# GpSimd's second triangular inversion: other slice sizes, and other places between the pieces of the layer tail

## The chip, the cores and the metric

The kernel runs on one NeuronCore of a Trainium2 chip. The time is that of the device for one launch, in microseconds (us). Five engines work side by side, each through its own list of instructions in order, and wait for each other on semaphores: TensorE (PE, with its weight loads as PEld), VectorE (DVE), ScalarE (ACT), GpSimd (POOL) and SyncE (SP, which issues all DMAs).

## The reference

The input x is 8 sequences of 1024 rows of 256. It goes through two layers, each "half a feed-forward, attention, half a feed-forward", with a layer normalisation in front of every part:

```
x = x + 0.5 * L0_ffn(ln(x))      # silu-gated, weights int / 127
x = x + L0_attn(ln(x))           # gated delta rule, 16 heads, short convolution
x = x + 0.5 * L0_ffn(ln(x))
x = x + 0.5 * L1_ffn(ln(x))      # token shift: x + mu * (x - x_prev), relu squared
x = x + L1_attn(ln(x))           # rotary, causal softmax in blocks of 64
x = x + 0.5 * L1_ffn(ln(x))
```

The delta rule is a recurrence over time, S = a (S - b k (k S)) + k v with output S q, for each head. The kernel computes it in chunks of 64 rows: within a chunk the recurrence becomes a triangular system, so that each chunk and each pair of heads needs the inverse of a 64x64 unit triangular matrix.

## The kernel before

The 8192 rows are worked in 16 groups of 512 rows. A group is 8 chunks of 64 rows by 8 pairs of heads. For a group p the program runs the first feed-forward, the projections with their convolutions, `prepare` (decay masks and the triangular matrices AT), and then `recurrence`, the walk over the chunks c = 0 to 7 with the state S. The rest of the layers for the group before (second feed-forward, shift layer, block attention, shift layer) is called the tail. Each engine has the tail as a generator whose pieces end at `yield`; `recurrence` draws from it with `fill(n)`, n pieces at fixed places of each chunk, by the table `FILL = [(2, 2, 2)] * 5 + [(1, 1, 1)] * 3 + [(1, 0, 0)]` after 11 pieces ahead of chunk 0 (FILL_FIRST). The order of every engine's instructions is thus written out by hand; no scheduler changes it.

The inverses are made in two halves of 4 chunks. A 64x64 block is cut into 32x32 diagonal cells and the block under them. DMAs gather the 128 cells of a half, one to a partition, into M (in the tile WO). GpSimd inverts them by substitution, 30 steps j = 1 to 30, each a product and a sum over j x (31 - j) elements (`substitute`, lines 1049 to 1059; L1055 and L1058), then sets the diagonal and writes a transposed copy (`finish_cells`; L1062, L1064), which raises `sub_done`. SP then runs `spill` (L389, L390) and `scatter` (L397, L399), and TensorE and ScalarE make the off-diagonal blocks: `inverse_q` and `inverse_t`, for the second half on TensorE in chunks 3 and 4.

The first half is inverted in `prepare` and ahead of chunk 0. This case is about the second half, whose 30 steps stand in GpSimd's `recurrence` between the pieces of its tail. These pieces are:

- `rstd` (L971): the power -0.5 of a variance that the DVE has made, for a layer normalisation. GpSimd alone makes the powers. The two in the third slot of chunk 0 feed `normal` (L463) for the shift layer's second half of rows and the attention's first.
- `rotated` (L981): the sum of the two rotary products, second slot of chunk 1.
- `masked_keys` (L990): first and second slot of chunk 2.

Between the second and third slot stands, from chunk 1 on, the power over the mean squares of the chunk before (FR, L1137): it waits for `ms_ready`, which the DVE's `mean_square` (L888, L891) raises, and the DVE's `normalise` (L865) waits for it (`fr_ready`).

On the DVE, `recurrence` of chunk c runs `right_side` (L855), `fill`, `fill`, `s_update` (L873), `keys` (L881), `mean_square` of c - 1, `fill`, `normalise` of c - 1. Of its tail this case touches `mix` (L532 to L541), the shift layer's weighted differences of neighbouring rows: one subtraction (L537) and four multiply-adds (L541) whose tensor operands all lie in SBUF. TensorE's `shift` waits for it (`xr_ready`, `xk_ready`; the matmuls with WKR and WR), and the transposition of a normalised half (`transposed`, L1530, four transposes) waits for two `normal` instructions.

Of the kernel before, what the change touches and what calls it, by code (L numbers as in the profile page):

```python
# [23 lines left out]
SUB = 32  # L24
# [50 lines left out]
def bass_macaron(nc, x_in, w_gate, w_up, w_down, wq, wk, wv, wab, a_log, dt_bias, wo, conv_w,  # L75
                 w_qk, w_va, w_out, w_r, w_k, w_v, mu, consts, out):
    ctx = ExitStack()
    with ctx:
# [9 lines left out]
        def v3(ap, a):  # L88
            return ap.rearrange("p (a b) -> p a b", a=a)

        def over(ap, n, w):

            return ap.unsqueeze(1).broadcast_to([ap.shape[0], n, w])

        def each(ap, n, w):

            return ap.unsqueeze(2).broadcast_to([ap.shape[0], n, w])
# [867 lines left out]
        def _(pool):  # L965
# [84 lines left out]
            def substitute(first, last):  # L1050

                for j in range(first, last):
                    w = SUB - 1 - j
                    tmp = v3(TMP[:, 0:j * w], j)
                    q.tensor_tensor(out=tmp, in0=each(cells[:, 0:j, j], j, w), in1=over(cells[:, j, j + 1:SUB], j, w),  # L1055
                                    op=ALU.mult)
                    pool.drain()
                    q.tensor_tensor(out=cells[:, 0:j, j + 1:SUB], in0=cells[:, 0:j, j + 1:SUB], in1=tmp, op=ALU.add)  # L1058
                    pool.drain()

            def finish_cells():
                q.memset(M[:, 0:SUB * SUB:SUB + 1], 1.0)  # L1062
                pool.drain()
                q.tensor_copy(v3(TMP, SUB), M.rearrange("p (j i) -> p i j", j=SUB))  # L1064
                pool.drain().then_inc(sub_done, 1)
# [43 lines left out]
            def recurrence():  # L1109
                rest = tail()  # L1110

                def fill(n):
                    for _ in range(n):
                        next(rest)

                for k in range(FILL_FIRST):
                    fill(1)
                    if 1 <= k < 8:
                        substitute(15 + 2 * k, 17 + 2 * k)
                    if k == 7:  # L1120
                        finish_cells()
                pool.wait_ge(m_loaded, 16)
                pool.sem_inc(m_loaded, -16)
                for c in range(CHUNKS + 1):
                    fill(FILL[c][0])
                    if c < 3:
                        substitute(1 + 10 * c, 6 + 10 * c)
                    if c < CHUNKS:
                        fill(FILL[c][1])
                    if c < 3:  # L1130
                        substitute(6 + 10 * c, 11 + 10 * c)
                    if c == 2:
                        finish_cells()
                    if c >= 1:
                        pool.wait_ge(ms_ready, 1)
                        pool.sem_inc(ms_ready, -1)  # L1136
                        q.tensor_tensor(out=FR[:, :], in0=MS[:, :], in1=NHALF[:, :], op=ALU.pow).then_inc(fr_ready, 1)  # L1137
                    if c == CHUNKS:
                        fill(FILL[c][1])
                    fill(FILL[c][2])  # L1140
                for _ in rest:
                    pass
# [4 lines left out]
            with pool.Fori(0, B * GROUPS) as n:  # L1147
                for k in (0, 1, 0, 1):
                    rstd(k)
                for i in range(QK_TILES):  # L1150
                    pre, hist = PRE[i % 4], HIST[:, i * 3:i * 3 + 3]
                    pool.wait_ge(pre_ready, 1)
                    pool.sem_inc(pre_ready, -1)
                    q.tensor_copy(pre[:, 0:3], hist)
                    pool.drain()
                    q.tensor_copy(hist, pre[:, G:G + 3]).then_inc(halo_ready, 1)
                prepare()
                recurrence()
# [963 lines left out]
```

## Time and profile before

| | |
|---|---|
| three timed runs | 8726.12 us median (8711.05 to 8732.96) |
| the profiled execution | 8721.15 us, of which 8718.9 us is the span from first to last instruction |
| mean granted TensorE clock | 0.877 |
| PE busy | 7030.1 us, 81% |
| DVE busy | 4602.7 us, 53% |
| POOL busy | 2416.1 us, 28% |
| ACT busy | 2624.7 us, 30% |

The span divides into 16 groups of some 526 to 536 us. A share of busy time is an average over stages with different limits: within one chunk TensorE, the DVE and ScalarE hand work to each other in turn, and GpSimd with little work of its own stands in the middle of such a hand-over when it makes a power. So what counts is, for each place, which wait ends last there. The rows below are nearly all from one group, whose second inversion starts at 2394.45 us.

### The profile page before, as it was taken

The page shows a single profiled execution, that of the slowest core. Times are in us where ns is not written, and L with a number is a line of the kernel's source. Part 1 is how long each engine was busy: PE and PEld are TensorE (multiplying, and loading weights), DVE is VectorE, ACT ScalarE, POOL GpSimd, SP SyncE. Part 2 cuts the span into 40 slices and gives each one's busy share as a digit, 9 for nine tenths or more (in the row PEclk, how much of TensorE's full clock was granted, in tenths as well). Part 3 has the DMA queues.
Part 4 walks back from the last instruction along what each step waited for, and adds up shares of the span by engine and source line. Part 5 has one row for each costly group of instructions (what it writes and reads, how often), then busy time and mean ns, then how long its engine had stood idle before and what let it go on. Part 6 is the DMA issues. An engine that isn't in the chain of part 4 may idle for free. (4 is left out here: it accounts for less than half of the span.)

```text
span 8718.9 us, 157003 instructions
## 1 busy us (share of the span) xinstructions
PE 7030.1 (81%) x57416; PEld 5045.5 (58%) x57416; DVE 4602.7 (53%) x9955; ACT 2624.7 (30%) x5274; POOL 2416.1 (28%) x3681
## 2 busy tenths in 40 slices
PE   7788887877878788887888878878787887878886
PEld 4655646656565565655556465565655656556564
DVE  6445464554645536554464645546455464544643
ACT  3223242332423214242242422324233242321421
POOL 2314233041321413214132230423305132141321
PEclk9888888888988888888888888888888888888888
DMA  1100101001000100000000110010100100010000
GB/s 50 32 23 19 32 20 30 25 19 44 19 20 25 28 35 19 20 30 23 35 19 21 31 30 25 19 44 8 30 25 19 44 19 20 25 28 35 19 21 4
DMA packets 376002, 225.75 MB, mean 26 GB/s; under 512 B 336880, under 2 KB 353392, under 8 KB 366960
## 3 DMA queue, kind: packets, MB, share of 16 engines
q1 hardware_dynamic: 375152, 214.71, 8.3%
q8 instruction: 498, 8.16, 0.4%
q14 instruction: 352, 2.88, 0.1%
HBM read 155.95 MB, written 58.72 MB: 25 GB/s over the span
## 5 line engine op out<-in xcount | busy, mean ns | idle before, releaser
L770 DVE SCALAR_TENSOR_TENSOR PS<-SC,CW,PS 128x512 f32<-128x512 f32 x1536 | 1156.1, 754 | 220.9 <-DVEq L768 136.8
L1472 PE MATMUL PS<-CST,SC 128*128 128x128 f32 x2776 | 506.0, 327 | 546.7 <-PEq L1530 241.8
L971 POOL TENSOR_TENSOR RSTD<-VAR,NHALF 128x2 f32<-128x2 f32 x200 | 143.5, 718 | 2518.1 <-POOLq L970 2518.1
L1472 PEld LDWEIGHTS PS<-CST,SC 128*128 128x128 f32 x2776 | 371.2, 166 | 686.3 <-issue 673.4
L1469 PE MATMUL PS<-S,KQ 64*64 64x128 f32 x8192 | 749.1, 302 | 0.0
L1469 PE MATMUL PS<-SC 128*64 128x32 f32 (+1 forms) x2720 | 380.8, 363 | 316.2 <-PEq L1578 175.8
L1137 POOL TENSOR_TENSOR FR<-MS,NHALF 128x8 f32<-128x8 f32 x128 | 209.9, 1640 | 1333.0 <-POOLq L1136 1189.8
L1469 PEld LDWEIGHTS PS<-S,KQ 64*64 64x64 f32 x8192 | 538.2, 151 | 69.5 <-issue 66.8
L1469 PE MATMUL PS<-XT,WV 128*128 128x512 f32 x1024 | 544.0, 659 | 36.7 <-PEq L1774 36.7
L1469 PE MATMUL PS<-XT,WQK 128*128 128x512 f32 x1024 | 546.9, 671 | 0.0
L1058 POOL TENSOR_TENSOR WO<-WO 128x30 f32<-128x30 f32 (+14 forms) x960 | 502.1, 523 | 136.4
L1055 POOL TENSOR_TENSOR WO<-WO 128x30 f32<-128x30 f32 (+14 forms) x960 | 473.3, 493 | 136.3 <-issue 13.8
L1469 PE MATMUL PS<-WO,VO 128*128 128x256 f32 x2048 | 497.0, 405 | 13.9 <-PEq L1924 13.9
L1469 PE MATMUL PS<-WV,SC 64*64 64x128 f32 x8192 | 506.4, 274 | 0.0
L1469 PE MATMUL PS<-XT,WG 128*128 128x256 f32 (+1 forms) x1200 | 456.7, 508 | 58.3 <-PEq L1521 27.1
L1469 PEld LDWEIGHTS PS<-WV,SC 64*64 64x64 f32 x8192 | 456.3, 135 | 58.9 <-issue 57.0
L1469 PEld LDWEIGHTS PS<-WO,VO 128*128 128x128 f32 x2048 | 416.1, 205 | 82.8 <-issue 19.8
L1469 PEld LDWEIGHTS PS<-SC 128*64 128x64 f32 x2720 | 158.5, 169 | 499.7 <-issue 498.7
L1469 PE MATMUL PS<-SC,CST 128*128 128x512 f32 (+1 forms) x848 | 360.5, 531 | 100.7 <-PEq L1826 54.1
L1469 PE MATMUL PS<-WV,WQK 64*64 64x128 f32 x4096 | 434.4, 292 | 0.0
L990 POOL TENSOR_TENSOR SC<-SC,CST 128x512 f32<-128x512 f32 x272 | 292.7, 1102 | 481.2 <-POOLq L1025 428.4
L1469 PE MATMUL PS<-XT,WU 128*128 128x256 f32 (+1 forms) x1200 | 419.9, 474 | 0.0
(156 smaller groups left out, 12729.7 us busy)
## 6 DMA issues: line engine op xcount, KB each, us to landing
WV<-in_wv SPq DMA_DIRECT2D x16, 2048.0 KB, 11.6
WO<-in_wo SPq DMA_DIRECT2D x16, 2048.0 KB, 7.9
WQK<-in_wq SPq DMA_DIRECT2D x16, 1024.0 KB, 5.4
WQK<-in_wk SPq DMA_DIRECT2D x16, 1024.0 KB, 7.5
cells_in<-SC SPq DMA_DIRECT2D x128, 128.0 KB, 2.7
WO<-cells_in SPq DMA_DIRECT2D x32, 512.0 KB, 3.6
cells_out<-WO SPq DMA_DIRECT2D x32, 512.0 KB, 2.6
cells_nat<-WO SPq DMA_DIRECT2D x32, 512.0 KB, 3.6
```

The lines of the kernel that those rows point to most:

```text
L770: op = v.scalar_tensor_tensor(y, pre[:, j:j + G], CW[:, i * TAPS + j:i * TAPS + j + 1], y, ALU.mult, ALU.add)
L971: q.tensor_tensor(out=RSTD[:, 2 * k:2 * k + 2], in0=VAR[:, 2 * k:2 * k + 2], in1=NHALF[:, 0:2], op=ALU.pow).then_inc(rstd_ready, 1)
L990: q.tensor_tensor(out=v3(KM[:, n * G:n * G + G], HB), in0=over(KTT[:, at:at + BLK], HB, BLK), in1=each(cst("hmask"), HB, BLK), op=ALU.mult ...
L1055: q.tensor_tensor(out=tmp, in0=each(cells[:, 0:j, j], j, w), in1=over(cells[:, j, j + 1:SUB], j, w), op=ALU.mult)
L1058: q.tensor_tensor(out=cells[:, 0:j, j + 1:SUB], in0=cells[:, 0:j, j + 1:SUB], in1=tmp, op=ALU.add)
L1137: q.tensor_tensor(out=FR[:, :], in0=MS[:, :], in1=NHALF[:, :], op=ALU.pow).then_inc(fr_ready, 1)
L1469: return nc.tensor.matmul(out_, l, r, start=start, stop=stop)
L1472: return nc.tensor.matmul(out_, in_, ident, is_transpose=True, start=True, stop=True)
```

## The change

GpSimd's 30 substitution steps of the second half are cut differently and put earlier. Before: six slices of five steps, two in each of chunks 0, 1 and 2 (after the first and after the second slot), with the closing after the last one. After: steps 1 to 12 and 13 to 24 in chunk 0, after its first and second slot, and steps 25 to 30 with the closing in chunk 1 after its first slot; none in chunk 2. In both kernels the same instructions run on every engine, and only GpSimd's order differs.

```diff
                 for c in range(CHUNKS + 1):
                     fill(FILL[c][0])
-                    if c < 3:
-                        substitute(1 + 10 * c, 6 + 10 * c)
+                    if c < 2:
+                        substitute((1, 25)[c], (13, SUB - 1)[c])
+                    if c == 1:
+                        finish_cells()
                     if c < CHUNKS:
                         fill(FILL[c][1])
-                    if c < 3:
-                        substitute(6 + 10 * c, 11 + 10 * c)
-                    if c == 2:
-                        finish_cells()
+                    if c == 0:
+                        substitute(13, 25)
                     if c >= 1:
                         pool.wait_ge(ms_ready, 1)
```

On GpSimd in chunk 0, around the two `rstd` of the third slot (L971). In the kernel before, step 10 stands ahead of them and step 11 behind:

```order
L1055 TENSOR_TENSOR WO<-WO 128x210
L1058 TENSOR_TENSOR WO<-WO 128x10x21
L971 TENSOR_TENSOR RSTD<-VAR,NHALF 128x2 x2
L1055 TENSOR_TENSOR WO<-WO 128x220
L1058 TENSOR_TENSOR WO<-WO 128x11x20
```

The same place in the changed kernel, where steps 23 and 24 stand ahead and steps 25 and 26 behind:

```order
L1055 TENSOR_TENSOR WO<-WO 128x184
L1058 TENSOR_TENSOR WO<-WO 128x23x8
L1055 TENSOR_TENSOR WO<-WO 128x168
L1058 TENSOR_TENSOR WO<-WO 128x24x7
L971 TENSOR_TENSOR RSTD<-VAR,NHALF 128x2 x2
L1055 TENSOR_TENSOR WO<-WO 128x150
L1058 TENSOR_TENSOR WO<-WO 128x25x6
```

So 14 steps more stand ahead of the two powers.

On GpSimd in chunk 1 and the start of chunk 2, around the power FR (L1137), in the kernel before (`rotated` is L981, `masked_keys` L990):

```order
L981 TENSOR_TENSOR SC<-SC 128x512 x2
L1055 TENSOR_TENSOR WO<-WO 128x240
L1058 TENSOR_TENSOR WO<-WO 128x16x15
L1055 TENSOR_TENSOR WO<-WO 128x238
L1058 TENSOR_TENSOR WO<-WO 128x17x14
L1055 TENSOR_TENSOR WO<-WO 128x234
L1058 TENSOR_TENSOR WO<-WO 128x18x13
L1055 TENSOR_TENSOR WO<-WO 128x228
L1058 TENSOR_TENSOR WO<-WO 128x19x12
L1055 TENSOR_TENSOR WO<-WO 128x220
L1058 TENSOR_TENSOR WO<-WO 128x20x11
L1137 TENSOR_TENSOR FR<-MS,NHALF 128x8
```

And in the changed kernel:

```order
L1058 TENSOR_TENSOR WO<-WO 128x30
L1062 MEMSET WO 128x32
L1064 COPY WO<-WO 128x1024
L981 TENSOR_TENSOR SC<-SC 128x512 x2
L1137 TENSOR_TENSOR FR<-MS,NHALF 128x8
L971 TENSOR_TENSOR RSTD<-VAR,NHALF 128x2
L990 TENSOR_TENSOR SC<-SC,CST 128x512 x8
```

The five steps between `rotated` and FR are gone, the whole inversion and its closing stand ahead of `rotated`, and the eight products of `masked_keys` in chunk 2 follow each other without steps between them.

## Rows read from the trace of the kernel before

**Rows 1.** Timeline of POOL, chunk 1: start, duration, line, operation, operands, [idle before].
```profile
2469.56 0.61 POOL L1055 TENSOR_TENSOR WO<-WO 128x240 f32<-128x240 f32 x1
...
2476.76 0.62 POOL L1058 TENSOR_TENSOR WO<-WO 128x220 f32<-128x220 f32 x1
2477.61 1.65 POOL L1137 TENSOR_TENSOR FR<-MS,NHALF 128x8 f32<-128x8 f32 x1 [0.24 <-POOLq L970]
```
**Rows 2.** Timeline of the DVE, chunk 1, same columns.
```profile
2472.39 0.17 DVE L891 SCALAR_TENSOR_TENSOR MS<-MS,ST 128x8 f32<-128x8 f32 x1
...
2473.55 1.06 DVE L551 SCALAR_TENSOR_TENSOR XB<-SC,XB 128x512 f32<-128x512 f32 x1
...
2475.98 1.29 DVE L579 TENSOR_TENSOR SC<-PS,CST 128x512 f32<-128x512 f32 x2
2479.41 1.29 DVE L865 TENSOR_TENSOR WV<-PS,FR 128x512 f32<-128x512 f32 x2 [2.14 <-DVEq L864]
2480.61 2.15 DVE L855 SCALAR_TENSOR_TENSOR WV<-PS,NBG,VO 128x128 f32<-128x128 f32 x8
2482.68 0.72 DVE L463 TENSOR_SCALAR SC<-XB,MVR,RSTD 128x256 f32<-128x256 f32 x2
```
**Rows 3.** Groups of the DVE by line, whole span: count, busy us, mean ns, idle before.
```profile
L865 DVE TENSOR_TENSOR WV<-PS,FR 128x512 f32<-128x512 f32 x256 | 164.7, 684 | 157.6 <-DVEq L864 157.6
```
**Rows 4.** Timeline of PE, chunk 1.
```profile
2483.55 2.79 PE L1472 MATMUL PS<-CST,SC 128*128 128x128 f32 x12 [5.55 <-PEq L1530]
```
**Rows 5.** One line's instructions, L551: duration min/median/max in ns.
```profile
L551 DVE SCALAR_TENSOR_TENSOR XB<-SC,XB x68: 691/692/1074, 317.0 to 8715.7; 128x512 f32<-128x512 f32 x68
```
**Rows 6.** Timeline of POOL, the slices of chunks 0, 1 and 2, first and last rows.
```profile
2394.45 0.24 POOL L1055 TENSOR_TENSOR WO<-WO 128x30 f32<-128x30 f32 x1 [0.51 <-POOLq L1123]
...
2405.23 0.58 POOL L1058 TENSOR_TENSOR WO<-WO 128x210 f32<-128x210 f32 x1
2443.04 0.71 POOL L971 TENSOR_TENSOR RSTD<-VAR,NHALF 128x2 f32<-128x2 f32 x1 [37.23 <-POOLq L970]
...
2446.55 0.57 POOL L1055 TENSOR_TENSOR WO<-WO 128x220 f32<-128x220 f32 x1
...
2453.85 0.69 POOL L1058 TENSOR_TENSOR WO<-WO 128x240 f32<-128x240 f32 x1
...
2491.29 0.57 POOL L1055 TENSOR_TENSOR WO<-WO 128x210 f32<-128x210 f32 x1
...
2497.13 0.48 POOL L1055 TENSOR_TENSOR WO<-WO 128x150 f32<-128x150 f32 x1
```
**Rows 7.** Timeline of the DVE: `mix` in chunk 0, then in chunk 1.
```profile
2425.27 1.67 DVE L541 SCALAR_TENSOR_TENSOR SC<-SC,MU,XT 128x256 f32<-128x256 f32 x4
...
2451.77 3.06 DVE L541 SCALAR_TENSOR_TENSOR SC<-SC,MU,XT 128x256 f32<-128x256 f32 x4
```
**Rows 8.** Timeline of POOL and of the DVE in an earlier group: slice start, `mix`.
```profile
793.49 0.24 POOL L1055 TENSOR_TENSOR WO<-WO 128x30 f32<-128x30 f32 x1 [0.51 <-POOLq L1123]
...
826.20 1.67 DVE L541 SCALAR_TENSOR_TENSOR SC<-SC,MU,XT 128x256 f32<-128x256 f32 x4
```
**Rows 9.** Timeline of PE: the two `shift` stages of chunks 0 and 1.
```profile
2427.24 3.44 PE L1469 MATMUL PS<-SC,WKR 128*128 128x256 f32 x8 [4.81 <-PEq L1521]
...
2457.36 1.99 PE L1469 MATMUL PS<-SC,WKR 128*128 128x256 f32 x8
```
**Rows 10.** Timeline of POOL, chunk 2: the closing of the inversion.
```profile
2503.91 0.47 POOL L1055 TENSOR_TENSOR WO<-WO 128x130 f32<-128x130 f32 x1
...
2509.35 1.98 POOL L1064 COPY WO<-WO 128x1024 f32<-128x1024 f32 x1
```
**Rows 11.** Timeline of PE, chunk 3: `inverse_q` of the second half.
```profile
2525.64 1.25 PE L1469 MATMUL PS<-WO,SC 32*32 32x32 f32 x64
```
**Rows 12.** Windows: stretch, length, busy of PE PEld DVE ACT POOL, granted clock, DMA share.
```profile
2478.00:2483.55 5.55, 0.00 (x0) 0.03 (x1) 4.00 (x12) 0.00 (x0) 1.92 (x2) 0.81 0.00 0
2483.55:2491.34 7.79, 5.66 (x16) 2.97 (x17) 0.00 (x0) 1.79 (x3) 4.06 (x5) 0.50 0.01 3
```

## The prediction

> **What bounds the kernel now.** I read the timelines of GpSimd, the DVE and TensorE over the same stretch of one group, chunks 0 to 3, and asked at each move which wait ended last there. Whole-span shares say little here: GpSimd is busy 28% and could hold the 30 steps anywhere, so only the places count where somebody waits for GpSimd.
>
> There is one such place in the kernel before. In chunk 1 the DVE has raised `ms_ready` with its instruction at 2472.39 (0.17 us), but GpSimd is inside steps 16 to 20 and makes the power FR only at 2477.61 [rows 1, 2]. The DVE comes free at 2475.98 + 1.29 = 2477.27 and sits until 2479.41: an idle of 2.14 us, then `normalise`, `right_side` and the two `normal` follow with no pause [rows 2]. TensorE has run dry meanwhile and waits 5.55 us for these `normal` [rows 4]. So the chain through this place is GpSimd's slice, FR, three DVE stages, TensorE. The 16 groups show this wait alike, 2.12 to 2.14 us; together 34.2 us of the 157.6 us that the DVE idles ahead of L865 [rows 3].
>
> The other places have slack. The powers of chunk 0's third slot start at 2443.04, after GpSimd has been idle for 37.23 us [rows 6]; there GpSimd waits for the DVE. `inverse_q` of the second half runs at 2525.64 without a wait ahead of it [rows 11], so the scatter of the cells is in time already and an earlier closing is worth nothing by itself.
>
> **The change, part by part.** *Removed from in front of FR (chunk 1, after `rotated`).* With the five steps gone, GpSimd is free when `ms_ready` comes: FR starts about 2472.7, takes 1.65 us [rows 1], ends about 2474.4, before the DVE is free at 2477.27. The 2.14 us go. A second term comes with it: L551, `values`, took 1.06 us under these steps [rows 2], where its minimum and median are 0.69 us [rows 5]; it lies in the uninterrupted DVE run up to `normalise`, so 0.37 us more. Gain 2.14 + 0.37 = 2.51 us a group, 40.2 us in 16. What is late next there is the DVE's own run, and TensorE's wait of 5.55 us falls to about 3.0 us.
>
> *Removed from chunk 2.* Ten steps and the closing leave; no engine waited for them (GpSimd's waits there end on TensorE and the DVE). Taken at nothing.
>
> *Added in chunk 0.* Steps 1 to 24 now run on from the slice's start. Their length is in the rows: steps 1 to 10, 2394.45 to 2405.81, 11.5 us with the last drain; 11 to 15, 2446.55 to 2454.54, 8.0 us; 16 to 20, 2469.56 to 2477.38, 7.8 us; 21 to 24, 2491.29 to 2497.13, 5.8 us [rows 1, 6]. Sum 33.1 us, so GpSimd is done at about 2427.6. Queued behind are the two powers, which can't start before 2443.04: 15 us of cover. If the cover went, each us would be paid on the chain DVE `normal`, TensorE.
>
> But GpSimd's steps now lie beside the DVE's `mix` of chunk 0, and that is on the path: TensorE stands idle 4.81 us and starts `shift` at 2427.24, 0.3 us after the last L541 ends at 2425.27 + 1.67 = 2426.94 [rows 7, 9]. The same four instructions took 3.06 us in chunk 1, where steps 13 to 15 ran beside them, against 1.67 us without [rows 7]: 1.39 us dearer. That row is my price. In the group at 2394 all of `mix` lies inside the 33.1 us. GpSimd's instructions there are those of steps 22 to 24, between the 0.69 us of step 15 and the 0.48 us of step 25 [rows 6], so between 0.69 and 0.48 of the price: 1.39 to 0.97, I take 1.2 us. In the group at 793 the L541 start 32.7 us after the slice's start [rows 8], when GpSimd has 0.4 us left; with the subtraction (L537) ahead of them, which can also meet a step, 0 to 1.0 us, I take 0.6. Of the 16 groups 7 are of the first kind and 9 of the second: 7 x 1.2 + 9 x 0.6 = 13.8 us. Everything after it is uninterrupted TensorE work and a DVE run, so I let it count in full.
>
> Beside this row stands a rule of the Trainium skill (SBUF — State Buffer, "Who interferes with whom") that speaks against the change: a DVE instruction with two SBUF inputs and a GpSimd instruction that reads SBUF exclude each other, each for its whole length. That the four got dearer agrees with it; that they paid 0.35 us each beside instructions of 0.6 to 0.7 us is less than a whole one. What the rule makes of the sum if taken at its full length is a rival below.
>
> *Added in chunk 1 ahead of `rotated`.* Steps 25 to 30 and the closing: 1.1 + (2509.35 - 2503.91) + 1.98 = 8.5 us [rows 10], from 2446.55 to 2455.1, and `rotated` ends only at 2469.56, where step 16 starts in the kernel before [rows 1]: over 10 us of cover. The DVE's `mix` of chunk 1 lies beside them as it lay beside steps 13 to 15. The trace before shows no two-SBUF DVE instruction against the copy L1064; it could hold the last L541 for its whole 1.98 us. `mix` ends at 2451.77 + 3.06 = 2454.83 and TensorE, which is busy, starts that `shift` at 2457.36 without a wait [rows 7, 9]: 2.5 us cover even that, and shorter steps could make it cheaper. I take 0; the bounds are 0 and, with the cover gone, 2 us a group.
>
> *Moved with it.* `sub_done` comes some 56 us earlier, so SP's second `spill` and `scatter` (eight DMAs) run at about 2455 to 2463 instead of behind 2511.33 [rows 10]. Their order on SP's queue is unchanged, and the next in it waits for `a_done` far later. No cost.
>
> *Sum.* -40.2 + 13.8 = -26.4 us. On the profiled execution's 8721.15 us that is 8694.8. This execution lies 5 us under the median of the runs shown, 8726.12, and inside their 8711 to 8733; I state 8695.
>
> **The rivals.**
> *Half of it lost to TensorE's clock.* From 2483.55 to 2491.34 the granted clock is 0.50, the lower of its two levels (1.2 GHz), behind an idle of 5.55 us; from the 5.55 us themselves the mean is 0.81 [rows 12]. If that stretch ends at the same moment whenever the work begins, the 2.51 us are worked through at half speed and are worth 1.25: -20.1 + 13.8 = -6 us, 8715. For it: the clock falls before the work begins already. Against: the fall need not stay where it is when the idle is shorter and moved. No change that can be measured.
>
> *More than the wait.* An idle of 3.0 instead of 5.55 us may let the clock stay up. TensorE's 5.66 us of work in that stretch [rows 12] would take 2.8 us less, up to 45 us in all; in half the groups 22 us: -26 - 22 = -48, 8673. For it: the shorter the idle, the less reason to fall. Against: the 4.81 us do not; the eight matmuls behind them take 3.44 us, and 1.99 at the other level [rows 9].
>
> *`mix` of chunk 0 waits for whole GpSimd instructions, in every group.* Four L541, each behind one instruction of 0.5 us, pay 2.0 us: -40.2 + 16 x 2.0 = -8 us, 8713. For it: GpSimd's instructions follow each other with hardly a gap there. Against: the row of 1.39 us beside longer ones, and that GpSimd is nearly through when `mix` starts in 9 groups. By the page named above this is what the lock would do.
>
> *Slower: `mix` of chunk 0 pays more than FR gives back.* Five DVE instructions, each held by one GpSimd instruction of at most 0.69 us, are 3.45 us; TensorE's idle of 4.81 us grows to 8, and a further stretch at the lower level costs 1.45 us for each eight matmuls of `shift` [rows 9], two such 2.9 us. 3.45 + 2.9 - 2.51 = +3.8 us a group, +61 us, 8782. It decides from 2.51 us a group on, and measurably from 2.51 + 26/16 = 4.1 us. Against it: the same instructions paid 1.39 us beside longer steps.
>
> *That the change doesn't do what it says* would need FR to wait for something else. `ms_ready` is raised 4.9 us before the slice ends, and only the DVE's work stands ahead of `normalise`; I give it no chance of its own.
>
> **How the numbers follow.** A change of under 0.3%, 26 us, can't be told from none by these measurements. Forecast 0.50, with an own range of 8680 to 8712; since its centre lies on that bound, I split it 0.32 faster and 0.18 same (the clock's rows leave more to win at FR than to lose at `mix`, as the latter already starts at the lower level). Half lost 0.17 and whole instructions 0.09, both same. More 0.13, faster. Slower 0.11. So faster 0.45, same 0.44, slower 0.11. The range runs from the deeper case, 8668, to a little beyond no change, 8732, where either of the two same cases meets a `mix` dearer by 1 us; the slower case is mostly outside.
>
> **What the profile after would show.** Right: no idle ahead of L865 in chunk 1 and FR some 3 us before `normalise`; L551 at 0.69 us there; TensorE's wait ahead of the 12 transposes near 3 us; L541 of chunk 0 at 2 to 2.9 us in the early kind of group and TensorE's wait there 5.4 to 6 us; the copy L1064 near 2455 with `shift` of chunk 1 still without a wait; GpSimd's two powers of chunk 0 still waiting for the DVE. Wrong: a wait of the DVE or TensorE for those powers or for `rotated`; the L541 of chunk 1 so late that `shift` waits; the idle ahead of the transposes unchanged, which would mean that another wait ends there; or the granted clock lower over chunks 0 to 2 than before, which would eat the sum.

## The result, and the profile after

Four runs of the changed kernel gave 8665.17 us (8660.23 to 8675.11), against 8724.94 us (8711.05 to 8732.96) for the kernel before: ratio 0.9937, 95% interval 0.9925 to 0.9949. The medians lie 60 us apart; by the ratio the changed kernel is 0.63% faster. The forecast was faster by 26 us, 8695 us, within 8668 to 8732: the way was right and the size less than half. The median lies 3 us under the range; by the ratio, 0.9937 x 8726 = 8671, it is just inside.

The first lines of the page after: the span, and each engine's busy us with its instructions.

```profile
span 8658.4 us, 157003 instructions
...
PE 6994.8 (81%) x57416; PEld 5012.8 (58%) x57416; DVE 4580.6 (53%) x9955; ACT 2626.2 (30%) x5274; POOL 2423.3 (28%) x3681
```

The same 57416 matmuls as before take 6994.8 instead of 7030.1 us, and what is left of the span, TensorE's idle time, is 1663.6 instead of 1688.8 us. Of the 60.5 us by which the span got shorter, 25 are idle time and 35 are matmuls that ran faster: TensorE's clock. The forecast had reckoned with the first kind alone. The second kind does not come in every execution. The fourth experiment below ran the same kernel again, and its profile is of the slowest of its five runs (8692.08 us, span 8690.0):

```profile
PE 7029.0 (81%) x57416; PEld 5039.2 (58%) x57416; DVE 4582.2 (53%) x9955; ACT 2626.9 (30%) x5274; POOL 2422.4 (28%) x3681
```

Its idle time, 1661.0 us, is that of the first profile, but its matmuls take hardly less than before.

GpSimd in chunk 1 after (the group whose second inversion starts at 2371 us), columns as in [rows 1].

```profile
2448.51 1.27 POOL L981 TENSOR_TENSOR SC<-SC 128x512 f32<-128x512 f32 x1 [0.44 <-POOLq L979]
2452.91 1.65 POOL L1137 TENSOR_TENSOR FR<-MS,NHALF 128x8 f32<-128x8 f32 x1 [3.13 <-POOLq L1136]
```

FR now waits 3.13 us for the DVE instead of the other way round. The DVE in the same stretch, answering to [rows 2]:

```profile
2452.56 0.17 DVE L891 SCALAR_TENSOR_TENSOR MS<-MS,ST 128x8 f32<-128x8 f32 x1
...
2453.73 0.69 DVE L551 SCALAR_TENSOR_TENSOR XB<-SC,XB 128x512 f32<-128x512 f32 x1
...
2455.79 1.33 DVE L579 TENSOR_TENSOR SC<-PS,CST 128x512 f32<-128x512 f32 x2
2457.03 1.28 DVE L865 TENSOR_TENSOR WV<-PS,FR 128x512 f32<-128x512 f32 x2
```

The idle of 2.14 us ahead of L865 is gone and L551 is back at 0.69 us. Over the whole span the DVE's idle ahead of L865 went from 157.6 us [rows 3] to 123.6, by 34.0 us, which is 16 times 2.13:

```profile
L865 DVE TENSOR_TENSOR WV<-PS,FR 128x512 f32<-128x512 f32 x256 | 164.6, 684 | 123.6 <-DVEq L864 123.6
```

TensorE after: `shift` of chunk 0, `shift` of chunk 1, and the 12 transposes, answering to [rows 4, 9].

```profile
2406.18 3.75 PE L1469 MATMUL PS<-SC,WKR 128*128 128x256 f32 x8 [4.93 <-PEq L1521]
...
2437.53 1.99 PE L1469 MATMUL PS<-SC,WKR 128*128 128x256 f32 x8
...
2461.17 2.13 PE L1472 MATMUL PS<-CST,SC 128*128 128x128 f32 x12 [3.00 <-PEq L1530]
```

The wait ahead of the 12 transposes is 3.00 us in all 16 groups, the wait for `mix` of chunk 0 4.93 to 5.76 us instead of 4.81, and `shift` of chunk 1 has no wait, as before. `mix` on the DVE in chunks 0 and 1 of this group, against [rows 7]:

```profile
2404.14 1.75 DVE L541 SCALAR_TENSOR_TENSOR SC<-SC,MU,XT 128x256 f32<-128x256 f32 x4
...
2431.71 1.68 DVE L541 SCALAR_TENSOR_TENSOR SC<-SC,MU,XT 128x256 f32<-128x256 f32 x4
```

The clock behind the 12 transposes, windows as in [rows 12]: the stretch before them, the stretch at the lower level, and the one behind that.

```profile
2455.40:2461.17 5.77, 2.77 (x37) 2.17 (x36) 5.55 (x17) 0.00 (x0) 0.70 (x1) 1.00 0.00 0
...
2461.87:2468.70 6.83, 4.65 (x14) 1.96 (x13) 0.12 (x1) 1.69 (x3) 4.05 (x4) 0.50 0.01 4
2468.70:2492.59 23.89, 18.34 (x256) 13.50 (x254) 14.96 (x31) 6.59 (x12) 5.78 (x5) 1.00 0.00 1
```

In the kernel before the clock was already down in the last part of the wait (mean 0.81) and stayed down through the next 7.79 us [rows 12], 10.2 us in all. In this group it is now up through the whole wait and falls for 6.8 us: one fall, but a shorter one.

The table gives the mean length in us of the stages of a group, worked out from the start times of the named instructions in the two timelines.

| stage, from ... to ... | before | after | 16 groups |
|---|---|---|---|
| `inverse_q` of the first half to `shift` of chunk 0 | 29.68 | 30.42 | +12 |
| to `shift` of chunk 1 | 30.70 | 30.90 | +3 |
| to the 12 transposes | 26.19 | 23.64 | -41 |
| to `inverse_q` of the second half | 42.18 | 41.64 | -9 |
| to FR of the last chunk | 148.33 | 146.87 | -23 |
| to the next group's `inverse_q` | 253.52 | 253.52 | 0 |

The third row is the step at FR, the first holds the price at `mix`. Nothing was foreseen in the fifth: chunks 3 to 7, where GpSimd's order is the same in both kernels. TensorE is granted the lower level there for 20.5 us a group before and 17.3 us after (summed over the granted clock of these stretches), while its idle time in the stage stays at 21.9 us: the stage got shorter by its clock alone. In the fourth experiment's profile the first five rows are 30.37, 31.07, 23.65, 41.76 and 147.84 us, with 19.4 us at the lower level in the fifth. The step at FR and the price at `mix` come again; the 23 us in chunks 3 to 7 are 8 there.

### The profile page after: what moved, and what is told of

It is laid out like the page before. It is cut to its first block and busy times, and to the rows that moved or that the text cites. A ratio compares the mean times of both kernels' runs of the same rounds, so it can differ in the third digit from the quotient of the medians.

```text
span 8658.4 us, 157003 instructions
## 1 busy us (share of the span) xinstructions
PE 6994.8 (81%) x57416; PEld 5012.8 (58%) x57416; DVE 4580.6 (53%) x9955; ACT 2626.2 (30%) x5274; POOL 2423.3 (28%) x3681
## 5 line engine op out<-in xcount | busy, mean ns | idle before, releaser
L971 POOL TENSOR_TENSOR RSTD<-VAR,NHALF 128x2 f32<-128x2 f32 x200 | 143.7, 719 | 2189.2 <-POOLq L970 2189.2
L1137 POOL TENSOR_TENSOR FR<-MS,NHALF 128x8 f32<-128x8 f32 x128 | 209.9, 1640 | 1496.6 <-POOLq L1136 1239.9
L1058 POOL TENSOR_TENSOR WO<-WO 128x30 f32<-128x30 f32 (+14 forms) x960 | 502.7, 524 | 136.4
L1055 POOL TENSOR_TENSOR WO<-WO 128x30 f32<-128x30 f32 (+14 forms) x960 | 474.1, 494 | 143.6 <-issue 13.8
L990 POOL TENSOR_TENSOR SC<-SC,CST 128x512 f32<-128x512 f32 x272 | 293.0, 1104 | 587.0 <-POOLq L1025 421.8
L1469 PEld LDWEIGHTS PS<-SC 128*64 128x64 f32 x2720 | 157.6, 168 | 500.7 <-issue 499.6
```

The source lines that it names most:

```text
L971: q.tensor_tensor(out=RSTD[:, 2 * k:2 * k + 2], in0=VAR[:, 2 * k:2 * k + 2], in1=NHALF[:, 0:2], op=ALU.pow).then_inc(rstd_ready, 1)
L990: q.tensor_tensor(out=v3(KM[:, n * G:n * G + G], HB), in0=over(KTT[:, at:at + BLK], HB, BLK), in1=each(cst("hmask"), HB, BLK), op=ALU.mult ...
L1469: return nc.tensor.matmul(out_, l, r, start=start, stop=stop)
```

## The experiments

Theory A: the waits give 40 us and cost some 10 at `mix`, and the rest of the 60 us is TensorE's clock. Theory B: the rest is something else that the change does, such as the earlier closing and scatter, or GpSimd's absence from chunk 2. Each ratio is to runs of the kernel before on the same chip.

**First: only FR is freed.** The kernel before, with steps 16 to 20 behind the third slot of chunk 1.

```diff
-                    if c < 3:
+                    if c < 3 and c != 1:
                         substitute(6 + 10 * c, 11 + 10 * c)
...
                     fill(FILL[c][2])
+                    if c == 1:
+                        substitute(16, 21)
```

> The kernel before with one edit: steps 16 to 20 stand behind the third slot of chunk 1, so behind FR, and nothing else moves. Theory A (the gain is the DVE's wait for FR, and the rest is TensorE's clock following from it): the idle ahead of L865 in chunk 1 goes from 2.13 us to 0 and TensorE's wait ahead of the 12 transposes from 5.55 to 3.0 us; 'mix' of chunk 0 stays at 1.67 us and TensorE's wait there at 4.81 us. 40 us come from the wait; with a clock term like the changed kernel's (some 30 us) 8655 to 8690, so as fast as the changed kernel or up to 15 us faster. Theory B (a good part of the gain comes from the earlier closing and scatter, or from GpSimd leaving chunk 2): less than half of the changed kernel's gain, 8695 or more.

8637.64 us, ratio 0.9899 (0.9884 to 0.9914): 88 us faster, more than the changed kernel, and 17 us under the range that A gave. The idle ahead of L865 in chunk 1 is 0, `mix` and TensorE's 4.81 us in chunk 0 are untouched, and TensorE's wait ahead of the transposes is 3.3 us. The stage up to the transposes takes 23.99 us, 2.2 less, which is 35 us; the stage from the second half's `inverse_q` to the last FR takes 145.64 instead of 148.33, 43 us. Over the span the DVE's idle ahead of L865 is 34.1 us less than in [rows 3]:

```profile
L865 DVE TENSOR_TENSOR WV<-PS,FR 128x512 f32<-128x512 f32 x256 | 164.6, 684 | 123.5 <-DVEq L864 123.5
```

Neither the earlier closing nor an empty chunk 2, theory B's two candidates, is needed for the gain.

**Second: FR is late again.** The changed kernel, with steps 25 to 30 and the closing behind `rotated`.

```diff
-                    if c < 2:
-                        substitute((1, 25)[c], (13, SUB - 1)[c])
-                    if c == 1:
-                        finish_cells()
+                    if c < 1:
+                        substitute(1, 13)
                     if c < CHUNKS:
                         fill(FILL[c][1])
                     if c == 0:
                         substitute(13, 25)
+                    if c == 1:
+                        substitute(25, SUB - 1)
+                        finish_cells()
```

> The changed kernel with steps 25 to 30 and the closing moved from the first to the second slot of chunk 1, so in front of FR again: 8.5 us of GpSimd work there instead of the 7.8 us of before. Everything else is as in the changed kernel: the two long slices in chunk 0, nothing in chunk 2, the scatter 33 us earlier than before. Theory A: the DVE's idle ahead of L865 is back at 2.1 + 0.7 = 2.8 us, TensorE's wait near 6 us, 'mix' of chunk 0 dear as in the changed kernel (+0.65 us a group): 16 x (0.7 + 0.65) = 22 us slower than before, about 8745 (8725 to 8760 with the clock). Theory B: half of the gain or more stays, 8695 or less.

8739.35 us, ratio 1.0015 (1.0005 to 1.0024): all of the gain is gone, and a little is lost, as A has it. The DVE's idle ahead of L865 grows by 24.2 us over before [rows 3], 1.5 us a group instead of the 0.7 expected, and TensorE's wait ahead of the transposes is 6.73 us:

```profile
L865 DVE TENSOR_TENSOR WV<-PS,FR 128x512 f32<-128x512 f32 x256 | 164.8, 685 | 181.8 <-DVEq L864 181.8
```

This kernel keeps GpSimd out of chunk 2 and closes the inversion earlier than the kernel before, and is slower than it. So neither of theory B's candidates gives the gain; the place in front of FR decides.

**Third: nothing beside `mix` of chunk 0.** The changed kernel with slices of 12, 7 and 11 steps.

```diff
-                        substitute((1, 25)[c], (13, SUB - 1)[c])
+                        substitute((1, 20)[c], (13, SUB - 1)[c])
...
-                        substitute(13, 25)
+                        substitute(13, 20)
```

> The changed kernel with slices of 12, 7 and 11 steps: GpSimd is through with chunk 0 about 26 us after the slice's start, before 'mix' begins. Theory A: L541 of chunk 0 at 1.67 us and TensorE's wait there back at 4.81 us, which saves the 0.65 us a group that the changed kernel pays there, 10 us in all, 8655 (8640 to 8665). 'mix' of chunk 1 runs beside steps 22 to 26 and becomes about 1 us dearer, hidden behind TensorE. Rival: the price at 'mix' is absorbed by TensorE's clock, and the time is that of the changed kernel within 5 us.

**Fourth: the changed kernel once more**, beside the first three.

> The changed kernel once more, beside the others on the same chip: 8665 by all theories.

The third gave 8662.93 us (8649.88 to 8669.29), ratio 0.9920 (0.9906 to 0.9934); the fourth 8679.36 us (8662.27 to 8692.08), ratio 0.9939 (0.9925 to 0.9953). In the third TensorE's wait for `mix` is back at 4.81 us and L541 of chunk 0 at 1.67 us in every group, while L541 of chunk 1 takes 2.56 us, hidden: the price at `mix` is what the trace says. But the five runs of the changed kernel spread over 30 us and overlap with those of the third, so 16 us between the medians are not told from none. Twice measured, the changed kernel stands at 0.9937 and 0.9939, its median 60 and 47 us under that of the kernel before.

**Fifth to seventh: matmuls in TensorE's waits, too many of them.** A filler is a matmul whose result is overwritten; it needs no data that isn't there.

```diff
+                def warm(ps, n):
+                    for _ in range(n):
+                        mm(ps, ident, WG[:, 0:G])
...
                     ps, h = claim(name), int(name[1])
+                    warm(ps, {"x1a": 10, "x1s": 0}.get(name, 0))
                     pe.wait_ge(txn_ready, 2)
```

> The kernel before with ten matmuls more on TensorE (ident by 512 columns of WG into the bank that the transposes overwrite afterwards; 4.6 us at the upper clock level by the 0.46 us of such a matmul) in its 5.55 us wait ahead of the 12 transposes of chunk 1; their result is overwritten. GpSimd's order is that of before. Theory A says that beside the wait itself TensorE's clock counts, which falls in such waits: with the wait filled, the granted clock stays at the upper level behind it, the 12 transposes take about 1.9 instead of 2.79 us and the stretch up to the next long wait gets 2 to 3 us shorter, with the DVE's 2.13 us idle unchanged: 8675 to 8695. Rival: the clock's share is only noise of this comparison and filling a wait brings nothing: 8725 or more.

> The changed kernel with five such matmuls (2.3 us) in what is left of that wait, 3.0 us. Theory A: the clock stays up behind it, 1 to 2.5 us less a group: 8625 to 8660. Rival: nothing, 8665 to 8680.

> Slices of 12, 7 and 11 steps, with such matmuls in four waits of TensorE: eight ahead of 'shift' of chunk 0, eight ahead of the transposes of the second half in chunk 1, five ahead of the 12 transposes, eight ahead of the third product of the softmax weights in chunk 2. Theory A: in these four stretches the lower level is granted for some 27 us a group, TensorE busy for four fifths of it; at the upper level that work takes 11 us less: 8663 - 16 x 11 = 8490 (8450 to 8560). Rival: 8650 or more.

8760.90 us, ratio 1.0048 (1.0035 to 1.0062); 8667.89, 0.9938 (0.9925 to 0.9952); 8627.47, 0.9889 (0.9874 to 0.9904): misses, by an error of size of mine. In the fifth:

```profile
2477.65 8.85 PE L1469 MATMUL PS<-WG,CST 128*128 128x512 f32 x20
2486.34 1.47 PE L1472 MATMUL PS<-CST,SC 128*128 128x128 f32 x12
```

Ten fillers are 20 records of 0.44 us: a matmul written once stands twice in the trace, and I had counted a record as a whole one. They made the stage up to the transposes 3.1 us longer. The clock held, and the 12 transposes took 1.47 instead of 2.79 us, but that is less than the overrun. The sixth came out as its rival had it; the seventh, 8627.47, lies under its rival's 8650 and far from the 8490 of theory A.

**Eighth: a smaller dose.** The kernel before with step 20 alone behind the third slot of chunk 1.

```diff
-                        substitute(6 + 10 * c, 11 + 10 * c)
+                        substitute(6 + 10 * c, (11, 20, 31)[c])
...
                     fill(FILL[c][2])
+                    if c == 1:
+                        substitute(20, 21)
```

> The kernel before with only step 20 behind the third slot of chunk 1: steps 16 to 19 stay in front of FR, which comes 1.5 us earlier. Theory A: the DVE's idle ahead of L865 is 2.13 - 1.5 = 0.6 us, TensorE's wait 4.0 us; by the wait alone 8726 - 16 x 1.5 = 8702, and with a clock term that need not grow in step with the wait 8665 to 8705. Rival (only the wait counts, no clock): 8702 within 5 us, three fifths of the first experiment's 40 us and nothing beyond.

8644.32 us (8640.44 to 8649.48), ratio 0.9915 (0.9901 to 0.9928): 73 us faster by a step of 1.5 us, 21 us under the range that A gave, and not the rival's 8702. The wait did what was forecast (idle of 0.65 us ahead of L865, 4.08 us ahead of the transposes, the stage up to them 24.71 us, 1.5 shorter: 24 us).

```profile
2452.58 2.79 PE L1474 MATMUL PS<-CST,SC 128*128 128x128 f32 x12 [4.08 <-PEq L1532]
```

The other 49 us are not wait. 46 of them lie in the stage from `inverse_q` to the last FR, 145.45 us, where the lower level is granted for 13.7 us a group instead of 20.5. TensorE's idle time in that stage is 21.9 us a group before and 22.0 here, and its matmuls take 126.5 and 123.5 us, so it is the clock. And the time doesn't follow the wait in proportion: 0.65 us of wait and none (the first experiment) differ by 14 us by their ratios, 2.13 and 0.65 by 73.

**Ninth to eleventh: the clock kept up in all three.** Fillers of the right size in four waits of chunks 0 to 2, in the kernel before, the changed kernel and the first experiment's (in the last two 3 instead of 5 ahead of the 12 transposes, `x1a`).

```diff
+                    warm(ps, {"x1a": 5, "x1s": 5}.get(name, 0))
                     pe.wait_ge(txn_ready, 2)
...
+                    ps = claim(f"k{h}{'su'[n]}")
+                    if h == 0 and n == 0:
+                        warm(ps, 5)
                     pe.wait_ge(xr_ready, 1)
...
-                    ps = claim(f"k{h}{'su'[n]}")
...
                     ps = claim(f"av{h}{i}")
+                    if h == 0 and i == 2:
+                        warm(ps, 5)
                     pe.wait_ge(pt_ready, 1)
```

> The kernel before with filler matmuls in four waits of TensorE, sized by the 0.88 us that one took in the fifth to seventh experiments: five each ahead of 'shift' of chunk 0, of the second half's transposes in chunk 1, of the 12 transposes, and of the third product of the softmax weights (4.4 us in waits of 4.7 to 5.5 us). Their results are overwritten. GpSimd's order is that of before. With the clock kept up through chunks 0 to 3 the lower level's 29 us a group there go, some 10 us of time: 8725 - 16 x 10 = 8565 (8510 to 8610). This is the base for the next two.

> The changed kernel with the same fillers (three ahead of the 12 transposes, whose wait is 3.0 us here). Theory A, by which the change's 60 us are 41 us of wait less 10 us at 'mix' and the other 30 us TensorE's clock: with the clock up in both, this kernel lies 30 us under the one above (20 to 40). Rival (the 30 us are something else that the change saves, such as GpSimd's absence from chunk 2): 55 to 65 us under it.

> The first experiment's kernel (only steps 16 to 20 moved behind FR) with the same fillers. Theory A: its 88 us were 35 us of wait (its stretch up to the 12 transposes was 2.2 us shorter) and 53 us of clock: 35 us under the ninth experiment's kernel (25 to 45). Rival: 80 us or more.

On one chip: 8560.83 us (8556.39 to 8565.79), 8538.12 (8533.90 to 8539.96) and 8530.41 (8520.25 to 8540.11); the ratios to the kernel before are 0.9820 (0.9807 to 0.9834), 0.9793 (0.9780 to 0.9807) and 0.9786 (0.9770 to 0.9801). With the clock mostly up in chunks 0 to 2 the change is worth 23 us instead of 60, and the first experiment's 30 instead of 88, as theory A has it and its rival has not. The mean granted clock of the ninth and tenth is 0.910 and 0.906, against 0.877 and 0.882 without fillers. From the first half's `inverse_q` to the second half's the lower level is granted for 19.4, 19.8 and 19.1 us a group in the three, against 47.7 in the kernel before; in chunks 3 to 7, where nothing is filled, for 13.0, 14.9 and 14.3.

The waits that GpSimd causes are still there in the ninth: the DVE's idle of 2.13 us ahead of L865 is unchanged. The stage up to the 12 transposes takes 26.19, 23.70 and 24.02 us in the three, so 40 and 35 us less, and the stage up to `shift` of chunk 0 takes 11 us more in the tenth, the price at `mix`. That is about what the 23 and 30 us are.

**Twelfth: what the others point to.** Slices of 12, 7 and 11, fillers in seven waits, and GpSimd's last `masked_keys` of the second half ahead of an FR.

```diff
                     masked_keys(2)
+                    if h == 1:
+                        masked_keys(3)
                     yield
-                    masked_keys(3)
+                    if h == 0:
+                        masked_keys(3)
...
                 copied()
+                for _ in range(5):
+                    mm(bank(2), ident, WG[:, 0:G])
                 output_t(CHUNKS - 1, 0)
...
-            def transposes():
+            def transposes(warm):
+                for _ in range(warm):
+                    mm(bank(0), ident, WG[:, 0:G])
```

> What the others point to, put together: slices of 12, 7 and 11 steps, the same four fillers, three more (five matmuls ahead of the last chunk's first output transposes, five and two ahead of the next group's first two sets of transposes), and on GpSimd the last keys (masked_keys 3) of the second half made with the third, so ahead of the FR of chunk 4, behind which they stand now: TensorE waits 5.55 us for them. Theory A: 12_7_11 with the clock up about 8520, the keys 4 to 5.5 us a group, the other fillers 2 to 5 us a group: 8350 to 8450. Rival (waits just move on to the next place): 8500 or more.

8445.39 us (8435.75 to 8456.29), ratio 0.9686 (0.9671 to 0.9700): 3.1% faster than the kernel before, within A's range and the fastest of all that ran. The keys are this case's fault the other way round: there the work that TensorE waits for stands behind FR, for whose input GpSimd itself is waiting. In the changed kernel GpSimd in chunk 4:

```profile
2547.12 2.50 POOL L990 TENSOR_TENSOR SC<-SC,CST 128x512 f32<-128x512 f32 x2 [1.26 <-POOLq L986]
2556.88 1.65 POOL L1137 TENSOR_TENSOR FR<-MS,NHALF 128x8 f32<-128x8 f32 x1 [7.26 <-POOLq L986]
2558.49 2.50 POOL L990 TENSOR_TENSOR SC<-SC,CST 128x512 f32<-128x512 f32 x2
```

and in the twelfth, with the keys in front:

```profile
2488.51 2.05 POOL L990 TENSOR_TENSOR SC<-SC,CST 128x512 f32<-128x512 f32 x2 [2.42 <-POOLq L986]
2493.35 1.65 POOL L1140 TENSOR_TENSOR FR<-MS,NHALF 128x8 f32<-128x8 f32 x1 [2.79 <-POOLq L1139]
```

TensorE's wait there is 3.95 us, 5.55 in the changed kernel: 1.6 us a group, where 4 to 5.5 were expected. The keys are now ready 4 us before it ends, so it ends on something else; on what was not followed up. How much each of the three parts is worth was not measured apart.

## Why the prediction was right or wrong

*FR and L551: right, to the microsecond.* 2.51 us a group, 40.2 in all, were forecast; the stage up to the transposes is 2.55 us shorter, 41 us. FR is ready 2.5 us before `normalise` starts, and TensorE's wait is 3.00 us as foreseen. The second experiment takes it away again.

*`mix` of chunk 0: right place, somewhat too dear.* 13.8 us were forecast. TensorE's wait rose from 4.81 to 5.34 us in the mean, 8.5 us in all, and the stage with it by 12; L541 took 1.75 to 2.60 us. The rival of whole GpSimd instructions did not come, nor the slower one. The two kinds of group with their fixed start did not last either: when the earlier stages move, each group meets the steps at another point. The Trainium skill's lock (SBUF — State Buffer, "Who interferes with whom") agrees with the direction. That GpSimd can be the one that waits is seen in chunk 1, where its next to last step gave way: 0.64 us for L1058 at 128x58 beside `mix`, against 0.31 us alone in the kernel before, while L541 stayed at 1.68 us. Before, then after:

```profile
2507.84 0.31 POOL L1058 TENSOR_TENSOR WO<-WO 128x58 f32<-128x58 f32 x1
...
2431.16 0.64 POOL L1058 TENSOR_TENSOR WO<-WO 128x58 f32<-128x58 f32 x1
```

*Chunk 1's cover and chunk 0's powers: right.* `shift` of chunk 1 has no wait, and the powers of chunk 0 still wait for the DVE. The expected price at `mix` of chunk 1 didn't even come; it ended as the copy L1064 began, so the copy's lock was not put to the test.

*The clock: the step that failed.* The forecast let the clock stand for nothing on balance. That term measured: 60 us less the 23 that the change is worth with the clock held up is 37 us; by the page's matmul time it is 35. It is no fixed size: by the fourth experiment's medians it is 47 less 23, so 24 us, and in that one's profile, an execution 29 us shorter than the profile before, the matmuls give 1 us. The terms that the forecast did count, waits less `mix`, came out at 23 to 29 us against its 26. That the time came out at the edge of the range, and not far outside, is owed to the rival "More than the wait", which set the lower end, and not to the sum. That rival had the kind and over half of the size (22 us), and 0.13 of the chance, but looked for it in the stretch behind the transposes. There, up to `inverse_q`, lie 9 us of the first profile's gain; 23 us lie in chunks 3 to 7, where GpSimd's order is that of before. "Half of it lost", which let the end of the stretch at the lower level stand still, is refuted: the stretch behind the transposes shrank from 10.2 to 6.8 us in most groups.

*What stays open* is why just these shifts help in chunks 3 to 7. A shift of 1.5 us took 7 us a group from the lower level there; one of 2.55 us took 3 us in one execution and 1 in another. No run moved that stage by itself, so the rule by which a shift gains or loses there is not shown; only that TensorE's idle time there is the same (21.8 to 22.0 us a group in the profiles of the kernel before, of the changed kernel and of the first and eighth experiments) and the clock is not.

## What to carry to other kernels

An engine with little to do can still hold up a chain when a short hand-over stands behind a long job in its list: look not for its busy share but for the place where its idle time is smallest just ahead of an instruction that others wait for, and put the long job where that engine itself waits. Where TensorE waits several microseconds at many places, a saved wait can also move its clock. Here that was worth as much again in the medians, or more; its size did not follow the wait and changed between two executions of one kernel. To see what a change to the order is worth, compare both kernels also with those waits filled by idle matmuls, sized from a record of the very same matmul.

## What the runs showed of the hardware

Filling four waits of TensorE a group with matmuls whose results are thrown away made the kernel before 155 us faster (8716.06 to 8560.83 us, ratio 0.9820), with no other edit than that one bank is claimed ahead of a wait: the mean granted clock rose from 0.877 to 0.910. A single f32 matmul of 128x512 stands in the trace as two records of 0.44 us at the upper level. And a shift of GpSimd's work by one step of 1.5 us changed the time by 73 us, three times what it saves in waiting. Two executions of the changed kernel with the same idle time of TensorE (1663.6 and 1661.0 us) differ by 32 us, by the time that the same matmuls took (6994.8 and 7029.0 us).
